# Block 0 of a four-block graph network: one-hot buffers, mask loads and the order of the value gathers in the edge aggregation

### Which function is being tuned?

```python
h = layer_norm(node_feature, ln1_g, ln1_b)
qkv = (h @ Wqkv + bqkv).reshape(N, 3, H, DH)
q = qkv[:, 0] * D ** (-0.5); k = qkv[:, 1]; v = qkv[:, 2]
logits = jnp.einsum('ehd,ehd->eh', q[src], k[dst])
a = logits + dist_attn + path_attn
mx = jax.ops.segment_max(a, dst, num_segments=N)
e = jnp.exp(a - mx[dst])
s = jax.ops.segment_sum(e, dst, num_segments=N)
sa = e / s[dst]
msg = v[src] * sa[:, :, None]
agg = jax.ops.segment_sum(msg, dst, num_segments=N).reshape(N, D)
x = agg @ Wo + bo
h1 = node_feature + x
h2 = layer_norm(h1, ln2_g, ln2_b)
h2 = jax.nn.gelu(h2 @ W1 + b1, approximate=False) @ W2 + b2
return h1 + h2
```

### Which lines change?

Groups 0 to 5 use the two one-hot buffers as before; from group 6 on there are four, the two new ones over the first three value slots of x's place, so that the order of the slots changes, one slot fewer is skipped for reuse, and the reload of x waits for the last group instead of the second. The values of groups 1 and 2 are gathered before the conditioning is done. The values of groups 15 to 19 are gathered behind the logits of groups 3, 5, 7, 9 and 11; before, it was behind those of 0, 1, 2, 5 and 6. TensorE reads the tile mask before it waits for the group. The split of Wo moves from ScalarE's group 16 to 18 and from VectorE's group 17 to 19.

```diff
@@ -195,7 +195,16 @@
         AHEAD = 7
         OH16 = at(R_ATTR + 2 * CHUNKS * H0, AHEAD * HALF * W, p=TILE).bitcast(bf16).rearrange("p (k r n) -> p k r n", k=2, r=AHEAD * HALF)
         f32r = mybir.dt.float32r
-        OHF = at(R_Q0, 2, HALF, W, p=TILE)
+        OHF = [at(offset, HALF, W, p=TILE) for offset in (R_Q0, R_Q0 + HALF * W, R_X, R_X + HALF * W)]
+        PAIRED = 6
+
+        def onehot_place(group):
+            return OHF[group % 2 if group < PAIRED else group % 4]
+
+        def onehot_user(group):
+            if group < PAIRED:
+                return group - 2
+            return max(group - 4, PAIRED - 2)
         PROBS = at(R_ROWS, 4, HALF * H0, p=TILE)
         FLAGS = at(R_P + 6144 + NODES * H0, NT, CHUNKS, p=TILE)
         COUNTS_V, SCORES_V, LAST_STORE_V = 11, 2, 2
@@ -206,13 +215,17 @@
         def staged_by_act(count):
             return sum(n % H0 not in DVE_HEADS for n in range(count))
 
-        SLOTS = ([R_X + HALF * D * n for n in range(4)] + [R_P + HALF * D * n for n in range(6)] + [R_AFTER_K0]
+        BESIDE_V = 3
+        SLOTS = ([R_X, R_X + 3 * HALF * D, R_AFTER_K0, R_X + HALF * D, R_X + 2 * HALF * D] + [R_P + HALF * D * n for n in range(6)]
                  + [R_MASK + NT * W // 2 + HALF * D * n for n in range(SCORES_V)] + [R_W + HALF * D * n for n in (3, 5, 0, 1, 2)])
         VG = [at(offset, HALF, D, p=TILE) for offset in SLOTS]
-        REUSED = 2
+        REUSED = 1
 
         def slot_of(group):
             return group if group < len(SLOTS) else group - len(SLOTS) + REUSED
+
+        def values_behind_logits(group):
+            return AHEAD_V + (group - 3) // 2 if group % 2 and 3 <= group < 3 + 2 * (GROUPS - AHEAD_V) else None
 
         def landing(group):
             if group < EARLY_V:
@@ -459,10 +472,10 @@
             for j in range(2):
                 sp.wait_ge(sig(f"stage_stored{j}"), 32 * ((NT + 1 - j) // 2))
             load(WO0, feat_view(w_o0), "wo0")
-            sp.wait_ge(sig("msg_group_free"), 2)
-            node_transfer(X, rows_view(x), "ld_x")
             sp.wait_ge(sig("msg_group_free"), EARLY_V)
             node_transfer(at(R_C, NT * W, p=TILE), c2_d, "counts_back")
+            sp.wait_ge(sig("msg_group_free"), GROUPS)
+            node_transfer(X, rows_view(x), "ld_x")
             sp.wait_ge(sig("agg_done"), 1)
 
             def load_up(c):
@@ -591,12 +604,13 @@
 
             pool.wait_ge(sig("v0_stored"), 32)
             pool.wait_ge(sig("ld_idx"), 32)
-            gather_values(0)
+            for group in range(BESIDE_V):
+                gather_values(group)
             A.wait_filled(pool, ("cond",))
             for key in (("hid",), ("cond",)):
                 A.wait_evacuated(pool, key)
             pool.wait_ge(sig("cond_parts_ready0"), 1)
-            for group in range(1, COUNTS_V):
+            for group in range(BESIDE_V, COUNTS_V):
                 gather_values(group)
             pool.wait_ge(sig("masks_ready"), 1)
             pool.wait_ge(sig("counts_stored"), 32)
@@ -613,12 +627,10 @@
                 if group >= 4:
                     pool.wait_ge(sig("edge_logits_ready"), group - 3)
                 gather_logits(group)
-                ahead = group + AHEAD_V
-                if ahead < len(SLOTS):
-                    gather_values(ahead)
-                ahead -= REUSED
-                if len(SLOTS) <= ahead < GROUPS:
-                    pool.wait_ge(sig("msg_group_free"), slot_of(ahead) + 1)
+                ahead = values_behind_logits(group)
+                if ahead:
+                    if ahead >= len(SLOTS):
+                        pool.wait_ge(sig("msg_group_free"), slot_of(ahead) + 1)
                     gather_values(ahead)
             powers(front, pool_chain, NT)
             powers(front, pool_chain, 2 * NT)
@@ -690,7 +702,7 @@
                 if group >= 4:
                     act.wait_ge(sig("msg_group_free"), group - 3)
                 a.activation(PROBS[:, group % 4, :], sum_ring[:, group % 2, :], ACT.Exp).then_inc(sig("edge_probs_ready"), 1)
-                if group == GROUPS - 4:
+                if group == GROUPS - 2:
                     one_weight_high("wo0", WO0, 2)
             for k in range(FT):
                 A.wait_filled(act, ("at", k))
@@ -1044,9 +1056,9 @@
             for group in range(GROUPS):
                 hf, slot = group % 2, slot_of(group)
                 if group >= 2:
-                    dve.wait_ge(sig("msg_group_free"), group - 1)
+                    dve.wait_ge(sig("msg_group_free"), onehot_user(group) + 1)
                 for u in range(HALF):
-                    v.tensor_scalar(OHF[:, hf, u, :], iota16[0:TILE, :], dst_f[:, HALF * group + u:HALF * group + u + 1], None,
+                    v.tensor_scalar(onehot_place(group)[:, u, :], iota16[0:TILE, :], dst_f[:, HALF * group + u:HALF * group + u + 1], None,
                                     ALU.is_equal)
                 dve.wait_ge(sig(f"logits_gathered{group % 4}"), 16 * HALF * (group // 4 + 1))
                 v.tensor_tensor(sum_ring[:, hf, :], lg_ring[:, group % 4, :],
@@ -1059,7 +1071,7 @@
                                            PROBS[:, group % 4, u * H0:(u + 1) * H0].unsqueeze(2).to_broadcast([TILE, H0, DH0]),
                                            ALU.mult)
                 last.then_inc(sig("msg_ready"), 1)
-                if group == GROUPS - 3:
+                if group == GROUPS - 1:
                     one_weight_low(1, WO0, 2)
 
             dve.wait_ge(sig("agg_done"), 1)
@@ -1593,8 +1605,8 @@
                 mm(ps[0:TILE, 3584:3584 + 64], zero16[:, 0:TILE], zero16[:, 0:64], start=True, stop=True).then_inc(sig(name), 1)
 
             for group in range(GROUPS):
+                reached = pe.value_load(mask_i[0:1, group:group + 1], min_val=0, max_val=(1 << NT) - 1)
                 pe.wait_ge(sig("onehot_ready"), group + 1)
-                reached = pe.value_load(mask_i[0:1, group:group + 1], min_val=0, max_val=(1 << NT) - 1)
                 for j in range(NT):
                     with pe.If((reached & (1 << j)) > 0):
                         for u in range(group % AHEAD * HALF, group % AHEAD * HALF + HALF):
@@ -1617,13 +1629,13 @@
             for b in range(6):
                 mm(ps[0:TILE, 512 * b:512 * b + 512], zero16[:, 0:TILE], zero16[:, :], start=True, stop=True)
             for group in range(GROUPS):
-                hf, slot = group % 2, slot_of(group)
+                onehots, slot = onehot_place(group), slot_of(group)
+                reached = pe.value_load(mask_i[0:1, group:group + 1], min_val=0, max_val=(1 << NT) - 1)
                 pe.wait_ge(sig("msg_ready"), group + 1)
-                reached = pe.value_load(mask_i[0:1, group:group + 1], min_val=0, max_val=(1 << NT) - 1)
                 for j in range(NT):
                     with pe.If((reached & (1 << j)) > 0):
                         for u in range(HALF):
-                            onehot = OHF[:, hf, u, TILE * j:TILE * (j + 1)]
+                            onehot = onehots[:, u, TILE * j:TILE * (j + 1)]
                             mm(ps[0:TILE, 512 * j:512 * j + 512], onehot, VG[slot][:, u, :], start=False, stop=True, skip_group_check=True)
                             mm(ps[0:TILE, 2560 + H0 * j:2560 + H0 * (j + 1)], onehot, PROBS[:, group % 4, u * H0:(u + 1) * H0],
                                start=False, stop=True, skip_group_check=True)
```

### What did one profiled run look like?

One profiled execution on the slowest core, in us unless ns is written; L12 is line 12 of the kernel. 1 busy time (PEld: TensorE's weight loads), 2 busy tenths in 40 slices (PEclk: granted clock), 3 DMA queues, 4 the chain that ended last, 5 costly groups with the idle time before them and its releaser, 6 DMA issues.

```text
span 1365.2 us, 15096 instructions
## 1 busy us (share of the span) xinstructions
PE 1162.6 (85%) x5730; PEld 885.8 (65%) x5730; DVE 868.6 (64%) x1536; ACT 456.5 (33%) x673; POOL 265.5 (19%) x313
## 2 busy tenths in 40 slices
PE   5987733668779998799999999999999999879983
PEld 2644511334458986698789877798779877636552
DVE  6676743456545266667766567767766567946885
ACT  1110640000013452246234353245234442215781
POOL 1147438888501001100110001100100001110001
PEclk9988876879889999799999999999999999778897
DMA  6236886312030231211110201112010220100001
GB/s 180 65 90 185 262 282 150 67 34 50 4 124 1 86 99 53 85 62 63 31 41 22 100 24 54 41 62 63 14 49 32 100 62 32 38 0 1 1 1 38
DMA packets 47904, 93.97 MB, mean 69 GB/s; under 512 B 17200, under 2 KB 17600, under 8 KB 46418
## 3 DMA queue, kind: packets, MB, share of 16 engines
q1 hardware_dynamic: 27338, 71.77, 16.5%
q0 software_dynamic: 20480, 20.99, 6.7%
HBM read 74.65 MB, written 17.91 MB: 68 GB/s over the span
## 4 chain that ended last, share of the span: by engine, by line
PE 64%; DVE 13%; POOL 9%; ACT 5%; issue 5%; DMA 3%; SPq 0%; POOLq 0%; DVEq 0%; ACTq 0%
PE ps L1522 15%; PE ps L1469 14%; PE ps L1497 10%; POOL logit_ring L588 6%; PE ps L1502 5%; PE ps L1656 4%; PE ps L1556 4%; POOL arena L582 3%; PE ps L1602 2%; DMA logits_scratch<-arena 2%; PE ps L1627 2%; PE ps L1485 2%; ACT arena L782 1%; PE ps L1508 1%; DVE arena L1421 1%
## 5 line engine op out<-in xcount | busy, mean ns | idle before, releaser
L1469 PE MATMUL ps<-arena 125*128 125x314 f32 (+5 forms) x820 | 225.3, 453 | 15.9 <-DVE neg_max L1028 11.8
L1469 PEld LDWEIGHTS ps<-arena 125*128 125x128 f32 (+5 forms) x820 | 142.1, 186 | 88.6 <-DVE neg_max L1028 17.0
L566 POOL TENSOR_TENSOR var_eps<-mean_var,ln_consts 125x1 f32<-125x1 f32 x70 | 15.6, 223 | 930.6 <-DVE mean_var L1175 565.2
L1627 PE MATMUL ps<-arena 125*125 125x512 f32 x192 | 122.7, 733 | 73.9 <-DVE arena L1057 58.2
L582 POOL DMA_INDIRECT arena<-value_scratch,src_idx x80 | 99.9, 1248 | 75.9 <-issue 33.2
L588 POOL DMA_INDIRECT logit_ring<-logits_scratch,pair_idx x80 | 106.1, 1326 | 24.4 <-issue 24.1
L1556 PE MATMUL ps<-ident,arena 125*125 125x125 f32 x625 | 81.1, 284 | 15.6 <-ACT arena L858 7.7
L1556 PEld LDWEIGHTS ps<-ident,arena 125*125 125x125 f32 x625 | 75.9, 195 | 25.1 <-ACT arena L858 8.9
L1627 PEld LDWEIGHTS ps<-arena 125*125 125x125 f32 x192 | 33.5, 219 | 76.2 <-issue 76.0
L1628 PEld LDWEIGHTS ps<-arena 125*125 125x125 f32 x192 | 41.0, 213 | 56.8 <-issue 56.8
L1497 PE MATMUL ps<-input_high,weight_high 128*128 128x314 f32 x320 | 72.9, 309 | 2.7 <-DVE weight_low L1159 2.7
(11 more groups left out here) (267 smaller groups left out, 2618.3 us busy)
## 6 DMA issues: line engine op xcount, KB each, us to landing
logits_scratch<-arena SPq DMA_DIRECT2D x5, 2187.5 KB
arena<-in_m_w SPq DMA_DIRECT2D x8, 1024.0 KB, 6.4
arena<-in_w_up SPq DMA_DIRECT2D x4, 1024.0 KB, 5.5
arena<-in_w_down SPq DMA_DIRECT2D x4, 1024.0 KB, 7.5
arena<-in_wq SPq DMA_DIRECT2D x4, 1024.0 KB, 5.3
arena<-in_wk SPq DMA_DIRECT2D x4, 1024.0 KB, 5.2
arena<-in_wv SPq DMA_DIRECT2D x4, 1024.0 KB, 5.1
arena<-in_wo SPq DMA_DIRECT2D x4, 1024.0 KB, 5.3
```

The lines of the kernel that those rows point to most:

```text
L1469: last = mm(out_view[:, place:place + HALF_W], w, r[:, lo:lo + HALF_W], start=n == 0, stop=n == len(pairs) - 1 and not open_end)
L1627: mm(ps[0:TILE, 512 * j:512 * j + 512], onehot, VG[slot][:, u, :], start=False, stop=True, skip_group_check=True)
```

### How long did it take before?

| | |
|---|---|
| median of three runs | 1367.52 us (1365.2 to 1370.31) |
| the profiled execution | 1366.98 us, span 1365.2 us |
| PE busy | 1162.6 us (85%) |
| DVE busy | 868.6 us (64%) |
| POOL busy | 265.5 us (19%), of which 106.1 logit gathers (L588) and 99.9 value gathers (L582) |
| first logit gather of the loop issued | 202.7 us |
| first message matmul (L1627) | 221.7 us |
| end of the last group on PE | 393.8 us |
| granted PE clock from 290 to 320, 350 to 362, 362 to 393.8 us | 0.90, 0.72, 0.89 of full speed |
| DMA rate from 393 to 415 us, when the MLP weights load | 191 GB/s |

### What did the forecast say?

The prediction took GpSimd's gathers to set the pace first, with the gain in the tail: 11 to 14 us sooner, 0 to 2 us given back for x, net 12 us, giving 1355.5 us, range 1349 to 1362.

### What happened to the run time?

Faster: a run takes 0.9% less time than it did.

The changed kernel takes 1356.35 us (median of six runs, 1352.74 to 1359.2) against 1367.65 us for the kernel before beside it: a ratio of 0.991, 95% interval 0.989 to 0.993, or 11.3 us less. The profiled execution took 1355.65 us.

The account below looks back on a forecast made before the run.

Parts of the forecast that it names:

- TensorE works through groups 15 to 19 without gaps: Tail of the edge stage: with four buffers, 28 chunk products run without gaps, ending at 379.5 to 382.5, 11 to 14 us sooner.
- GpSimd finishes near 365 us as before: GpSimd's gathers in the edge stage: 20 value gathers are reordered and none removed, so the end stays near 365 us.
- The messages of group 15 are ready at 348.3 us, as today: Start of the tail: group 15's messages are ready at 345.78 + 2.5 = 348.3 us, from which TensorE's tail is counted.
- Messages ready in the early groups gain nothing: Early groups: TensorE runs ahead there, which gives nothing by itself, as the late logits arrive no sooner.
- TensorE starts at once when messages are ready: Before group 15: the tail is counted from 348.3 us, without the 1.8 us TensorE took to start before.
- The sum: TensorE's tail, groups 15 to 19: 28 x 1.075 + 1 = 31 us from 348.3, plus 3 at the lower clock.
- The late reload of x costs 0 to 2 us: After the last group: x (1.28 MB, some 6.7 us) loads ahead of the MLP's weights, delaying VectorE's splits; costs 0 to 2 us.
- The strongest counter-case: After the stage: x's reload delays weight splits and second norm by 6 to 7 us, TensorE's tail runs longer; about 1366 us.

### Why was the prediction right, and which terms it missed?

The changed kernel was forecast at 1355.5 us and measured at 1356.35 us, 11.3 us (0.8%) less than before. **The main cause is that VectorE no longer waits for TensorE to release one of two one-hot buffers.** With the four buffers put into the kernel before, and nothing else but what they need, the kernel took 1360.76 us beside 1368.5 us, and the edge stage ended at 386.5 us and not at 393.8. With the two buffers put back into the changed kernel, waits of 6.90 and 7.38 us came back before groups 17 and 19, the stage ended at 390.7 us and not at 382.7, and the kernel took 1364.27 us. So the buffers are worth 7 to 8 us of the 11. The other 4 us or so come from parts that had no term of their own in the forecast: the early gather of the values of groups 1 and 2, and the mask loads. That the number came out so close is in part luck, as the forecast gave all of its 12 us to the buffers.

Point by point:

- *TensorE works through groups 15 to 19 without gaps, 31 to 34 us, and the last group ends between 379.5 and 382.5 us.* The mechanism was right: 34.1 us without a gap, with the first two products at the lower clock. The end at 382.66 lies just past the range. The messages of group 19 were forecast near 370 and were ready at 370.4.
- *GpSimd finishes near 365 us as before.* The number held (365.84 after 365.43), the reason did not: the step took the gathers of values as merely reordered, so that nothing would move. GpSimd began the loop 2.7 us earlier, and then its gathers lost 3.1 us more beside VectorE's work. In the kernel before with four buffers alone it lost as much without the head start and was done at 368.7 us. With the values of groups 1 and 2 gathered late again, the loop's first logit gather went from 199.9 back to 203.0 us, the stage ended at 387.8 us and the kernel took 1361.69 us. This missing term is worth about 3 us by GpSimd's start and 5 us by that run's time. The latter is too much, as everything that is not the buffers is worth 4 to 5 us together.
- *The messages of group 15 are ready at 348.3 us, as today.* They were ready at 347.3, but at 350.4 with the buffers alone and at 351.7 without the early values. The start of the tail was taken as fixed. It moves with GpSimd's start and with the time that group 15's logits take to land, which varied between 6.2 and 9.1 us in these kernels.
- *Messages ready in the early groups gain nothing.* No run speaks against it: with the late values in their old order the messages of group 3 came 15 us later and the kernel took 1354.83 us, ratio 0.991, the same as the change.
- *TensorE starts at once when messages are ready.* The sum let the 1.8 us before group 15 vanish. It became 1.2 us; the mask loads ahead of the wait alone save 0.6 us at each group that TensorE waits for.
- *The late reload of x costs 0 to 2 us.* It did delay VectorE's splits of the first MLP weights: they ended 18.3 us after the stage and not 16.3, and the addition of x began 18.2 us after it and not 17.3. Yet nothing was given back: from the end of the stage to the end of the span there were 971.0 us and not 971.4. The MLP's first product came 33.7 us after the stage and not 35.2, while TensorE's granted clock in the projection's second stretch was 1.00 (394 to 404 us) against 0.86 (405 to 415 us in the kernel before). That is not the change's doing: in the kernel before with only the mask loads moved, where x is loaded early, the product came after 33.7 us too and the granted clock was 1.00.

The strongest counter-case, a second norm delayed by the whole transfer of x, did not occur.

### What carries over to other kernels?

Where two engines hand each other buffers and a third one feeds them in a steady stream, the depth of the ring shows at the end, when the feed has stopped and uneven groups (8, 4, 8, 4, 4 products) come one after another: read which engine waits for which in the last groups, not in the mean. A gather that is moved earlier can pay outside its own queue: here a store that GpSimd waited for was done 3 us sooner, most likely because the gathers were out of its way. So look for the next large transfer on the chain before calling such a move neutral. And when a tail is timed from a "fixed" event, ask what sets that event: here, by one execution, a bulk reload of 1.57 MB in front of small gathers made it 4 us later.

### What was not expected of the hardware?

- **A gather costs GpSimd more when VectorE works beside it.** In the changed kernel, of 103 gathers issued from 195 us on, the 45 that met neither a one-hot write nor a message multiplication took 1.21 or 1.22 us each; of the 34 that met a one-hot write 33 took longer, 1.62 us on the average; of the 24 that met only a message multiplication 19 took 1.21 to 1.29 us and five 1.38 to 1.52. In the seven other kernels' traces none that met neither was slow, either. The Trainium skill, page "SBUF — State Buffer", section "Who interferes with whom", says that a tensor_scalar of VectorE that runs in a two-port mode and issues first holds the ports that it shares with GpSimd for the whole instruction, while a tensor_tensor with both inputs in SBUF only meets GpSimd's reads; the one-hot write is a tensor_scalar and the multiplication a tensor_tensor, and the trace agrees in which of the two disturbs more. The multiplication is not harmless, though: in the kernel before, 15 of 30 gathers that met only it took more than 1.23 us. The total lost this way varied between 11.7 and 16.1 us from kernel to kernel, with two buffers (11.7, 12.4, 16.1) as with four (14.0 to 15.4); why it varies so was not settled.
- **Small gathers behind a bulk load land late.** The logits of group 15 landed 7.6 us after the start of their last gather while the counts were reloaded, 3.0 us being the median of the changed kernel, and 3.1 us with the reload moved. The Trainium skill, page "DMA: Bandwidth & Descriptors", section "Queues, rings and completion order", says that each DMA engine takes turns between its queues a packet at a time. The trace does not show that these turns are the whole delay: the reload kept the engines busy from 334 to 341 us (a mean share of 1.04 from 337 to 340), their share was down to 0.09 from 341 to 342, and the gather landed only at 344.3.
- **The clock after idleness.** In the changed kernel TensorE idled 5.82 us before group 15. Its granted clock was then 0.50 of full speed, the lower of its two levels (1.2 GHz), from 348.5 to 352.7 us, and the first products took 2.06 us each; from 354 us on it was 1.00 and they took 1.10 us. With the counts reloaded later it idled 0.53 us there and the first product took 1.11 us. The length of the idle stretch alone does not decide: with only the mask loads moved, 2.06 us followed an idle stretch of 2.11 us and 1.11 us one of 2.31.
